# Self-attention with Q and K projected straight into transposed form, and heads paired along the partitions

**Profiler page.** One profiled execution on the slowest core, in us unless ns is written; L12 is line 12 of the kernel. 1 busy time (PEld: TensorE's weight loads), 2 busy tenths in 40 slices (PEclk: granted clock), 3 DMA queues, 4 the chain that ended last, 5 costly groups with the idle time before them and its releaser, 6 DMA issues.

```text
span 696.2 us, 12461 instructions
## 1 busy us (share of the span) xinstructions
PE 618.3 (89%) x4046; PEld 480.6 (69%) x4047; DVE 345.5 (50%) x806; ACT 234.9 (34%) x468; POOL 215.1 (31%) x265
## 2 busy tenths in 40 slices
PE   6888999997896879898999999773999999999994
PEld 4588999986664667686877867662565666666662
DVE  4665654545986765685865956634111111111110
ACT  2722332233775325325344243331222222212221
POOL 2110110005885442535627436231111101111211
PEclk9979999999999799999999999985999999999998
DMA  9499000004200000000000002125015554435202
GB/s 343 160 261 250 20 1 1 2 0 182 123 2 1 0 1 2 2 1 16 1 17 9 9 16 108 68 100 181 15 31 188 180 182 150 120 122 172 46 16 77
DMA packets 21904, 55.28 MB, mean 79 GB/s; under 512 B 3008, under 2 KB 18368, under 8 KB 20160
## 3 DMA queue, kind: packets, MB, share of 16 engines
q1 hardware_dynamic: 17200, 47.95, 20.6%
q0 software_dynamic: 3504, 4.61, 3.6%
q10 hardware_dynamic: 1152, 2.10, 0.8%
HBM read 76.32 MB, written 15.16 MB: 131 GB/s over the span
## 4 chain that ended last, share of the span: by engine, by line
PE 53%; DVE 17%; POOL 10%; DMA 9%; issue 7%; ACT 2%; SPq 1%; POOLq 0%; DVEq 0%; ACTq 0%
PE p L374 10%; PE p L764 7%; POOL R L1652 7%; PE psc L764 7%; PE p L780 7%; DMA WM<-in_w_f_dram 6%; PE psc L374 4%; PE psc L657 2%; PE p L668 2%; PE p L540 1%; DVE R_halves L1444 1%; PE p L773 1%; DMA WM<-in_w_qkv_dram 1%; DVE e_sb L1274 1%; DVE sums L1278 1%
## 5 line engine op out<-in xcount | busy, mean ns | idle before, releaser
L1507 DVE TENSOR_TENSOR R<-R,psc 128x448 f32<-128x448 f32 x40 | 24.9, 621 | 125.0 <-PE psc L764 125.0
L374 PE MATMUL p<-WM_halves,xT_halves 128*128 128x352 f32 (+1 forms) x224 | 74.2, 379 | 0.0
L764 PE MATMUL p<-WM,R 128*128 (+1 forms) x160 | 68.7, 552 | 3.5 <-DMA WM<-in_w_f_dram 2.9
L764 PE MATMUL psc<-WM,R 128*128 (+1 forms) x160 | 66.7, 539 | 0.0
L780 PE MATMUL p<-WM,R 128*128 x266 | 60.5, 379 | 0.0
L780 PEld LDWEIGHTS p<-WM,R 128*128 128x128 f32 x266 | 50.5, 190 | 12.9 <-issue 7.1
L1062 ACT COPY R<-p 128x384 f32<-128x384 f32 (+1 forms) x39 | 20.7, 531 | 108.4 <-PE p L773 108.4
L1677 POOL DMA_INDIRECT summed<-R,ids x19 | 29.5, 1555 | 89.2 <-DVE R L1514 85.8
L1652 POOL TENSOR_TENSOR R<-R 128x512 f32<-128x512 f32 x40 | 51.1, 1293 | 16.4 <-DVE R L1382 13.5
L679 PE MATMUL p<-WM_halves,R_halves 128*128 128x256 f32 x384 | 50.4, 287 | 3.1 <-DVE R_halves L1444 3.1
L679 PEld LDWEIGHTS p<-WM_halves,R_halves 128*128 128x128 f32 x384 | 47.1, 191 | 8.6 <-issue 8.6
(11 more groups left out here) (210 smaller groups left out, 1288.7 us busy)
## 6 DMA issues: line engine op xcount, KB each, us to landing
WM<-in_w_f_dram SPq DMA_DIRECT2D x21, 2688.0 KB, 10.8
slots<-cst SPq DMA_DIRECT2D x64, 129.0 KB, 5.7
WM<-in_w_qkv_dram SPq DMA_DIRECT2D x1, 3072.0 KB, 10.0
WM<-in_w_b_dram SPq DMA_DIRECT2D x1, 2816.0 KB, 16.0
R<-slots SPq DMA_DIRECT2D x21, 129.0 KB, 2.4
WQ<-in_ctx_a_dram ACTq DMA_DIRECT2D x8, 256.0 KB, 7.8
WM<-in_w_o_dram SPq DMA_DIRECT2D x1, 2048.0 KB, 14.8
WM<-in_w_b_dram SPq DMA_DIRECT2D x1, 1408.0 KB, 18.6
```

The costliest lines, as they stand in the source:

```text
L374: mm = pe.matmul(out, half(a), half(b), start=(n == 0), stop=(n == len(terms) - 1))
L764: mm = pe.matmul(bank[2 * w + n][:, 0:HF], hsT[:, u, k * P:(k + 1) * P], WM[:, bass.ds(slot + o, HF)], start=(k == 0), stop=(k == KC - 1))
L1507: nc.vector.tensor_tensor(act_f[:, u, n * HF:(n + 1) * HF], silu_f[:, n, :], bank[2 + n][:, 0:HF], ALU.mult).then_inc(f_mul, 1)
```

**Timings so far.**

| What | Before |
|---|---|
| Time, median of 3 runs | 698.72 us (698.36 to 699.28) |
| Profiled execution | 698.12 us, span 696.2 us |
| TensorE matmuls busy | 618.3 us, 89% |
| VectorE busy | 345.5 us, 50% |
| ScalarE busy | 234.9 us, 34% |
| GpSimd busy | 215.1 us, 31% |

**Reference program.**

```python
h = rmsnorm(x, ln_w)                                # x: 16 x 64 x 256
q = (h @ wq).reshape(Bx, Sx, H, HD)                 # 16 heads of 128
k = (h @ wk).reshape(Bx, Sx, KVH, HD)               # 4 key heads
v = (h @ wv).reshape(Bx, Sx, KVH, HD)
q = apply_rope(q, cos, sin)
k = apply_rope(k, cos, sin)
k = jnp.repeat(k, rep, axis=2)                      # 4 query heads share a key head
v = jnp.repeat(v, rep, axis=2)
scores = jnp.einsum('bqhd,bkhd->bhqk', q, k) / math.sqrt(HD)
scores = jnp.where(causal[None, None], scores, jnp.finfo(scores.dtype).min)
attn = jax.nn.softmax(scores, axis=-1)
o = jnp.einsum('bhqk,bkhd->bqhd', attn, v).reshape(Bx, Sx, H * HD)
x = o @ wo + residual
```

**Modification.** Q and K are now projected with the weights stationary and the x of two tiles (256 columns) moving, so that they come out with head dimensions on the partitions: one "unit" holds two heads, 64 rotary pairs of each, in one bank for two tiles. Weight columns and the cosine and sine tables are laid out for that on the host; the transposes of Q and K and their copies go. Scores contract 64 partitions at a time, in two parts. The softmax's weights are made in place by GpSimd for all 128 partitions; a transposition turns two heads at once, and the product with V contracts 64 partitions, for each sequence and half. V is copied in four pieces, and its copies for both halves lie in separate tiles. Score shift and sums remain operations of VectorE over the whole tile, the exponential one of ScalarE. The loop has twelve steps: step s projects tile s's share of the pair, does the attention of tile s-2, the output product of s-3 and the routing of s-4. The two first loads of expert weights also wait for all V projections.

```diff
...
+        qk = R1[:, 2048:12288].rearrange("p (q u r n) -> p q u r n", q=2, u=NU, r=2)
+        v_d = [v.rearrange("p (b c n) -> p b c n", b=2, c=2) for v in (
+            vs[:, 0, :], vs[:, 1, :], R1[:, 12288:12800], R1[:, 12800:13312])]
+        e_d = e_sb[:, :].rearrange("p (j x k) -> p j x k", j=NH // 2, x=2)
+        aT_d = WM[:, n_m + P + S:n_m + P + S + 1024].rearrange("p (j n) -> p j n", j=NH // 2)
+        h2T = WM[:, n_m + P + S + 1024:n_m + P + S + 1024 + D]
+        oT = [R2[:, 1536:3584], aT[:, :]]
...
+            def d_unit(s, i):
+                n, t = US * s + i, 2 * (s // 2)
+                u = n % NU
+                pe.wait_ge(c_xl, NT + t + 2)
+                if s < 2:
+                    pe.wait_ge(wq_lo, (6, 8, 9, 10, 11)[u // 2])
+                if n == 0:
+                    pe.wait_ge(c_vc, NT)
+                    pe.wait_ge(c_qc, NT)
+                after(pe, d_rope, n - 1)
+                for r in range(2):
+                    o = u * D + r * P
+                    terms = []
+                    for k in range(KC):
+                        w = [v[:, k, o:o + P] for v in wqkv]
+                        x_ = [v[:, :, k * P:(k + 1) * P] for v in (xT, xTl)]
+                        terms.append((w, x_))
+                    mm = products(bank[n % 2][:, r * D:(r + 1) * D].rearrange("p (t n) -> p t n", t=2), terms)
+                mm.then_inc(d_u, 1)
+
+            def d_project_v(t):
+                pe.wait_ge(c_xl, NT + t + 1)
                 if t == 0:
...
+                    pe.wait_ge(wq_lo, 12)
+                    pe.wait_ge(c_ctc, 2 * NT)
+                after(pe, d_xp, t - 2)
+                after(pe, d_vc, 4 * t)
+                products(bank[4], [(x_halves(t, k), [v[:, k, NU * D:] for v in wqkv])
+                                   for k in range(KC)]).then_inc(d_v, 1)
...
             def d_scores(t):
...
+                p, o = t // 2, t % 2 * P
+                pe.wait_ge(d_qk, NU * (p + 1))
                 after(pe, s_sub, t)
                 pe.wait_ge(c_sub, NT)
                 pe.wait_ge(masked, 2)
...
                 for i in range(2):
                     pe.matmul(psc[:, i * 512:(i + 1) * 512].rearrange("p (h k) -> p h k", h=NH // 2),
                               half(ident_h), causal, start=True, stop=False)
+                for j in range(NH // 2):
+                    for r in range(2):
+                        for x in range(2):
+                            for b in range(2):
+                                v = slice(o + S * b, o + S * b + S)
+                                mm = pe.matmul(psc[S * b:S * b + S, x * 512 + j * S:x * 512 + (j + 1) * S],
+                                               qk[S * x:S * x + S, p % 2, 2 + j, r, v],
+                                               qk[S * x:S * x + S, p % 2, j // 4, r, v],
+                                               start=False, stop=(j == NH // 2 - 1 and r == 1))
+                mm.then_inc(d_sc, 1)
+
+            def d_turn_attn(t):
+                after(pe, d_oD, 4 * t)
+                if t == 0:
+                    pe.wait_ge(c_xl, NT + 2)
+                    pe.wait_ge(c_atD, NT)
+                for u in range(2):
+                    pe.wait_ge(s_w, 2 * t + u + 1)
+                    for i in range(4):
+                        mm = pe.transpose(bank[6 + u][:, i * P:(i + 1) * P], e_d[:, 4 * u + i].rearrange("p x k -> p (x k)"),
+                                          ident)
+                    mm.then_inc(s_t, 1)
+
+            def d_values(t):
+                pe.wait_ge(d_vc, 4 * min(t + 3, NT))
+                after(pe, d_xp, t)
+                after(pe, e_pos, t - 1)
+                for u in range(2):
+                    pe.wait_ge(s_cA, 2 * t + u + 1 if u == 0 else 2 * t + 2)
+                    for b in range(2):
+                        for x in range(2):
+                            out = bank[4 + 2 * u + x].rearrange("p (i n) -> p i n", i=4)[:, :, S * b:S * b + S]
+                            mm = pe.matmul(out, v_d[t % 4][S * x:S * x + S, b, u, :],
+                                           aT_d[S * x:S * x + S, 4 * u:4 * u + 4, S * b:S * b + S], start=True, stop=True)
+                            if b == 1:
+                                mm.then_inc(d_av, 1)
+
+            def d_outs(t):
+                pe.wait_ge(wo_lo, 4)
                 for h in range(NH):
...
                     if h % 4 == 0:
                         pe.wait_ge(d_oD, 4 * t + h // 4 + 1)
                     for i, j in ((0, 0), (0, 1), (1, 0)):
...
+                        mm = pe.matmul(bank[4][:, 0:D], half(oT[i][:, h * P:(h + 1) * P]), half(wo_d[j][:, h, :]),
                                        start=(h == 0 and i == j), stop=(h == NH - 1 and i == 1))
...
+            for s in range(NT + 4):
+                a, o, q = s - 2, s - 3, s - 4
+                project, attn = s < NT, 0 <= a < NT
                 if attn:
...
+                    d_scores(a)
+                if q >= 0:
+                    e_turn(q)
+                if project:
+                    d_unit(s, 0)
+                    d_unit(s, 1)
+                if q >= 0:
+                    e_logits(q)
+                if 0 <= o < NT:
+                    d_outs(o)
+                if project:
+                    d_unit(s, 2)
+                    d_unit(s, 3)
+                if q >= 0:
+                    e_ranks(q)
+                if project:
+                    d_unit(s, 4)
+                    d_project_v(s)
                 if attn:
...
+                    d_turn_attn(a)
+                    d_values(a)
+                if s % 2 == 1 and s + 1 < NT:
+                    d_turn_x(s // 2 + 1)
...
+            def d_exps(t):
+                act.wait_ge(s_sub, t + 1)
+                nc.scalar.activation(e_sb[:, :], e_sb[:, :], ACT.Exp, scale=1.0 / math.sqrt(HD)).then_inc(s_exp, 1)
+
+            def d_copy_v(t):
+                act.wait_ge(d_v, t + 1)
+                after(act, d_av, 4 * (t - 3))
+                for x in range(2):
+                    for b in range(2):
+                        src = bank[4][S * b:S * b + S].rearrange("p (c x n) -> p c x n", c=2, x=2)[:, :, x, :]
+                        nc.scalar.copy(v_d[t % 4][S * x:S * x + S, b], src).then_inc(d_vc, 1)
+
+            def d_copy_attn(t):
+                for u in range(2):
+                    act.wait_ge(s_t, 2 * t + u + 1)
+                    after(act, d_av, 4 * t)
+                    nc.scalar.copy(aT_d[:, 4 * u:4 * u + 4].rearrange("p j n -> p (j n)"), bank[6 + u]).then_inc(s_cA, 1)
+
+            def d_copy_o(t):
+                for kv in range(KV):
+                    act.wait_ge(d_av, 4 * t + kv + 1)
+                    after(act, d_wo, t)
+                    nc.scalar.copy(half(oT[0][:, kv * 512:(kv + 1) * 512]), bank[4 + kv]).then_inc(d_oA, 1)
+
+            for s in range(NT + 4):
...
+                if s < NT:
+                    d_copy_v(s)
+                if 0 <= a < NT:
+                    d_copy_attn(a)
+                    d_copy_o(a)
+                if s % 2 == 1 and s + 1 < NT:
+                    for i in range(2):
+                        t = s + 1 + i
+                        act.wait_ge(d_u, US * (s + 1))
+                        act.wait_ge(t_x, NT + s + 3)
+                        copy_x(NT + t, bank[US * (s + 1) % 2][:, i * D:(i + 1) * D], (d_v, s + 1))
...
+            def rope(s, i):
+                n = US * s + i
+                u, q, p = n % NU, n % 2, s // 2
+                dve.wait_ge(d_u, n + 1)
+                after(dve, d_qk, n - 1)
+                src = bank[q]
+                cos = c("cos").rearrange("p (o n) -> p o n", o=1).to_broadcast([P, 8, S])
+                sin = c("sin").rearrange("p (r o n) -> p r o n", r=2, o=1).to_broadcast([P, 2, 4, S])
+                nc.vector.tensor_tensor(ra[:, q, :].rearrange("p (x n) -> p x n", n=S),
+                                        src.rearrange("p (x n) -> p x n", n=S), cos, ALU.mult)
+                turned = bass.AP(src.tensor, src.offset + D, [list(src.ap[0]), [-D, 2], [S, 4], [1, S]])
+                nc.vector.tensor_tensor(rb[:, q, :].rearrange("p (r x n) -> p r x n", r=2, n=S), turned, sin,
+                                        ALU.mult).then_inc(d_rope, 1)
+
+            e_hd = e_d.rearrange("p j x k -> p x j k")
+
+            def d_shift(t):
+                dve.wait_ge(d_sc, t + 1)
+                link(nc.vector.tensor_reduce(mx[:, :], psc[:, :].rearrange("p (h k) -> p h k", h=NH), AX_X, ALU.max))
+                after(dve, s_t, 2 * t)
+                nc.vector.tensor_tensor(e_hd, psc[:, :].rearrange("p (x j k) -> p x j k", x=2, k=S),
+                                        mx[:, :].rearrange("p (x j o) -> p x j o", x=2, o=1)
+                                        .to_broadcast([P, 2, NH // 2, S]), ALU.subtract).then_inc(s_sub, 1)
+
+            def d_sums(t):
+                dve.wait_ge(s_exp, t + 1)
```

(235 more changed lines are left out.)

187 lines of the change are left out of this document (16 added, 171 removed).

**Estimate beforehand.** The prediction took TensorE's issued work per tile to bound self-attention. Steps of 45, 130, two of 16 and 9 us made about 216 us instead of 230, 14 us less: 685 us, range 668 to 704.

**Effect.** Change in run time: -2.7%.

| What | Before, on the same chip | After |
|---|---|---|
| Time, median | 699.0 us (698.36 to 699.53) | 679.44 us (678.6 to 682.19) |
| Ratio | 1 | 0.9727 (0.9698 to 0.9757) |
| Span of the profiled execution | 696.2 us | 676.7 us |
| TensorE matmuls busy | 618.3 us | 588.3 us |
| Row maxima, tile to tile, full steps | 28.1 us | 24.1 us |

What follows compares the result with a forecast made beforehand.

Steps and rivals of the forecast that it cites:

- TensorE's pace is the step, so the sum goes by its work: Self-attention: row maxima 28.1 us apart, TensorE hardly idle between them, so what TensorE issues per tile sets the time.
- The transpositions of Q and K: Per tile, twenty transposes of Q and K removed: five groups at 0.60 us, 3.0 us less TensorE work.
- The turned weights: Per tile, two of the four groups that turn the softmax weights removed, 1.2 us less.
- the projections: From 36 matmuls of 512 columns (8.3 us) to 60 of 256 and 6 of 512: 0.5 us more.
- scores and values: Scores: 2.0 us more, or about nothing if the array's quarters overlap; values: keep 3.68 us or halve it.
- the 3.5 in the middle of the estimate: TensorE's work per tile in self-attention: 1.7 to 5.5 us less, some 3.5 us in the middle.
- The new waits: Values wait for V copies and turned weights, every second tile for copies of x: 1 to 1.5 us per tile.
- The first three steps: Start of the longer attention pipeline, where two steps project only: 45 us for three steps.
- The five full steps: Middle of the attention pipeline: about 26 us a full step, 130 us for five.
- the two late ones: Two steps at the pipeline's end, without projections, running along the softmax chain: 16 us each.
- the last outputs: End of the attention pipeline, after the late steps: 9 us.
- The slower outcome that was named (708 us): Scores don't overlap, new copies stall TensorE over 3 us a tile, late steps cost 23.6 us; slower overall had 0.19.

**Why the prediction was right on the time and wrong on what held the old step.**

The forecast was 685 us (668 to 704) from a sum of TensorE's work per tile; 679.4 us were measured.

**Main cause.** The gain is TensorE's smaller work per tile, about 4.5 us by starts of instructions, and it counts only because the new order also takes apart a loop through four engines, which held the old steps. Four cases show it.

- Old order, old work: 699 us, 28.1 us a step.
- New order, with 4.8 us of idle or doubled transpositions and value products put back on TensorE: 697.5 us, 26.9 us a step.
- Old order with less work on TensorE: 715.0 us with the value product split by sequence alone; with 15 of the 20 transpositions of Q and K left out alone, 27.8 us for a step in the middle and 234.4 us for the whole stretch from the first projection to the last output product, instead of 232.9.
- New order and less work: 679.4 us, 24.1 us a step.

**"TensorE's pace is the step, so the sum goes by its work": failed.** The old step was held by two limits that lay close together. One was TensorE, with 1.5 us of gaps in 28.1. The other, and the tighter one, was the loop of softmax, rotation, GpSimd sums, transpositions, scores, routing and output remainders, which the chain of waits listed link by link and which the prediction did not follow. In the old kernel, with GpSimd's rotary sums and its softmax weights cut to a quarter of their columns and TensorE's work untouched, the step was 1.2 us shorter; with 15 of 20 transpositions left out, at most 0.35; with both, 2.2. The stretch from the first projection to the last output product took 219.6, 234.4 and 212.9 us in these three runs, beside 232.9; the last is as short as the changed kernel's 214.1.

After the change the scores of a tile use rotations made at least one step earlier, so the sums no longer stand between one tile's softmax and the next: TensorE's recorded waits for them fall from 7.2 us (19 times) to 1.2 (once). There the work counts, though not always whole. With the score products issued one quarter of the array after another, 5.0 us more work made the step 4.5 us longer; with 2.2 us of idle transpositions it grew by 1.2.

**The terms of the work.** The transpositions of Q and K were mis-sized: 3.0 us from their recorded 0.60 us a group, where the distance to the next start is 0.36 to 0.49 us, 2.2 in all. The turned weights (1.2 us forecast, 1.1 measured) and the projections (0.5 us more forecast, 0.35 measured) held. For scores and values the prediction left both outcomes open; the favourable ones came, no more for the scores (2.09 beside 2.02 us) and half for the values (2.0 beside 3.68 us). So the work fell by 4.5 us, not by the 3.5 in the middle of the estimate.

The Trainium skill, "TensorEngine Tiling (Array Packing)", section "Key Properties", says that different tiles of the array can load weights and multiply in parallel. This trace agrees: 128 score records took 2.09 us going round the quarters and 7.14 us one quarter after another.

**The new waits.** 1 to 1.5 us a step were forecast for copies ahead of the values and of x. Between 285 and 385 us TensorE waited 12 us in four steps, 3 a step, half of it for the copy of the turned weights. That is 1.5 us more than before, so the size held. The waits of the projections on the rotation were not seen: 1.0 us ahead of the fifth unit where it occurs in the full steps, and 8.9 us over the first three steps.

**The ends, and luck.** The parts of the sum missed in both directions. The first three steps were put at 45 us and took 52, with the rotation waits above and a granted clock of about 0.85. The five full steps were put at 130 us and took 120.3, the two late ones at 32 and took 29.9, the last outputs at 9 and took 11.8, at a granted clock of 0.71. So 216 us stand beside 214.1 measured: that the sum is so near is luck, since errors of 7, 10, 2 and 3 us in both directions largely cancel. Of the 5.6 us by which the total missed, 2.9 come from the stretch before, which was put at 230 us and is 232.9.

The slower outcome that was named (708 us) would have needed scores without overlap; with the scores in series the kernel took 715.7 us.

**What to carry to other kernels.**

When an engine is nearly full and the chain of waits also closes on itself at the same period, expect that both have to be shortened: walk the chain from one marker to the same marker of the next tile before summing one engine's work. Move the consumer a step or two behind its producers, and take work off the full engine as well: here the new order with the old work gained about 2 us, and new order and less work together 19.6. Price pipelined matmuls by the distance of their starts, and small products by whether neighbours use different parts of the array.

**What was not expected of the hardware.**

Taking work off TensorE made the kernel slower: with the value product of the old kernel split by sequence alone, TensorE idled 2.9 us ahead of the output product, the granted clock then read 0.50, and the kernel took 715.0 us instead of 699.2. About 0.6 us of this gap came from an extra wait of the output product in that run. Gaps of 1.0 to 2.0 us in the changed kernel's full steps between 300 and 400 us left the granted clock at 1.00.

The Trainium skill, "TensorE: Matmul & The Clock Gate", section "Part 1: The HAM clock gate", says that the gate sets half or full rate by how busy the engine has recently been. The traces agree: 24 output matmuls took 5.3 us at a granted clock of 0.50 and 3.0 us at 1.00.
